# A large model kernel: attention quads of heads taken two at a time

**Profile.** How to read it: one execution, slowest core, us unless ns; L and a number is a source line. 1 busy time by engine, 2 the same in 40 slices (tenths; PEclk the granted TensorE clock), 3 DMA queues, 4 the chain that set the end, 5 groups by cost and what they waited for, 6 DMA issues and landing times.

```text
span 2548.8 us, 62925 instructions
## 1 busy us (share of the span) xinstructions
PE 2192.4 (86%) x24972; PEld 1757.2 (69%) x24972; DVE 1818.7 (71%) x4683; ACT 1150.6 (45%) x2567; POOL 1444.6 (57%) x1536
## 2 busy tenths in 40 slices
PE   5989879989899998899999786896798988997982
PEld 4866668766677666776667665885476866787972
DVE  6698778888888887888767876223889898675232
ACT  5235565356643565445455242453243433343541
POOL 3775537665567655676557665344858452514475
PEclk8999989999999999999999897998898998998996
DMA  3000000000000000000000004995000000006993
GB/s 130 5 5 1 1 1 4 4 2 1 2 3 4 3 1 2 3 5 2 1 34 2 18 2 124 300 357 172 21 23 22 14 18 5 12 26 197 353 332 97
DMA packets 98037, 147.21 MB, mean 58 GB/s; under 512 B 32017, under 2 KB 72465, under 8 KB 97489
## 3 DMA queue, kind: packets, MB, share of 16 engines
q1 hardware_dynamic: 88656, 124.55, 14.6%
q0 software_dynamic: 9088, 18.63, 2.8%
HBM read 126.56 MB, written 16.58 MB: 56 GB/s over the span
## 4 chain that ended last, share of the span: by engine, by line
PE 53%; DVE 26%; POOL 8%; issue 7%; ACT 3%; DMA 2%; SPq 1%; POOLq 0%; DVEq 0%; ACTq 0%
PE PS L999 6%; PE PS L634 5%; PE PS L1969 5%; PE PS L1953 4%; PE PS L1019 4%; PE PS L1010 3%; PE PS L1478 3%; PE PS L1472 3%; DVE z L615 2%; POOL GOT L1620 2%; PE PS L624 2%; PE PS L986 2%; DVE mx L1004 2%; DVE P L1006 2%; PE PS L1094 1%
## 5 line engine op out<-in xcount | busy, mean ns | idle before, releaser
L991 POOL TENSOR_TENSOR km<-qk,Cs 128x1024 f32<-128x1024 f32 x256 | 487.4, 1912 | 286.5 <-ACT qk L1138 166.8
L999 PE MATMUL PS<-km,qk 128*64 128x256 f32 x2048 | 293.7, 398 | 4.9 <-POOL km L991 2.6
L1982 ACT ACTIVATE wh<-PS,we 128x128 f32<-128x128 f32 x624 | 174.4, 374 | 207.1 <-PE PS L1953 206.6
L1866 POOL DMA_INDIRECT wx<-x,INV x156 | 150.0, 962 | 170.9 <-PE PS L1960 129.2
L1004 DVE TENSOR_REDUCE mx<-PS 128x8 f32<-128x512 f32 x256 | 175.6, 686 | 74.3 <-PE PS L999 73.0
L1019 PEld LDWEIGHTS PS<-V,PT 128*64 128x64 f32 x4096 | 157.2, 141 | 70.7 <-issue 26.1
L1019 PE MATMUL PS<-V,PT 128*64 128x66 f32 (+1 forms) x4096 | 182.3, 225 | 18.5 <-DVE PT L1176 10.5
L1010 PE MATMUL PS<-Cs,P 128*128 128x128 f32 x1024 | 166.5, 290 | 36.3 <-ACT P L1368 26.5
L1953 PE MATMUL PS<-wxT,we 128*128 128x128 f32 x1248 | 170.8, 285 | 18.9 <-issue 13.2
L1969 PE MATMUL PS<-we,wh 128*128 128x128 f32 x1248 | 172.9, 284 | 16.1 <-DVE wxT L1999 14.2
L1006 DVE TENSOR_TENSOR P<-PS,mx 128x512 f32<-128x512 f32 x256 | 177.0, 691 | 8.8
(11 more groups left out here) (344 smaller groups left out, 5386.9 us busy)
## 6 DMA issues: line engine op xcount, KB each, us to landing
we<-in_wf SPq DMA_DIRECT2D x78, 578.0 KB, 6.2
we<-in_wl SPq DMA_DIRECT2D x78, 578.0 KB, 6.3
yf<-wy SPq DMA_DIRECT2D x78, 64.0 KB
ys<-wy SPq DMA_DIRECT2D x78, 64.0 KB
x<-X SPq DMA_DIRECT2D x32, 128.0 KB, 2.0
R<-in_wa SPq DMA_DIRECT2D x1, 3072.0 KB, 15.0
wx<-x,INV POOLq DMA_INDIRECT x156
X<-in_x SPq DMA_DIRECT2D x4, 512.0 KB, 15.0
```

Of the source, the lines that this page charges most:

```text
L991: return e.tensor_tensor(A.km.rearrange("p (b j t) -> p b j t", b=NB, j=4), bc(v3(A.qk[:, W:2 * W], NB), 2, 4), bc(bc(masks, 1, NB), 3, 64 ...
L999: i = e.matmul(o, A.qk[:, 64 * b:64 * b + 64], A.km[:, W * b:W * b + W], not causal, True)
L1866: e.indirect_dma_start(out=WB[s].x[n_ % 2], out_offset=None, in_=x1[half_of(q)], in_offset=bass.IndirectOffsetOnAxis(ap=INV[half_of(q)][:, ...
L1982: i = e.activation(B.h[:, 128 * f:128 * f + 128], ps(s, 1)[:, 128 * f:128 * f + 128], ACT.Relu, bias=w[:, 512 + f:513 + f])
```

**Old kernel.**

| | before |
|---|---|
| median of three runs | 2546.33 us |
| profiled execution's own time | 2550.62 us |
| span of its trace | 2548.8 us |
| mean granted TensorE clock, share of full | 0.942 |
| TensorE matmul busy | 2192.4 us, 86% |
| VectorE busy | 1818.7 us, 71% |
| GpSimd busy | 1444.6 us, 57% |
| ScalarE busy | 1150.6 us, 45% |
| chain that ended last: TensorE, VectorE, GpSimd, ScalarE | 53%, 26%, 8%, 3% |

**Reference program.**

```python
def _mha(x, y, ..., causal):
    q = jnp.einsum('bsc,hcd->bhsd', xn, wq)
    k = jnp.einsum('btc,hcd->bhtd', yn, wk)
    v = jnp.einsum('btc,hcd->bhtd', yn, wv)
    a = jax.nn.softmax(jnp.einsum('bhsd,bhtd->bhst', q, k) * D ** (-0.5), axis=-1)
    if causal:                     # only the first of the two; after the softmax
        s, t = (a.shape[-2], a.shape[-1])
        mask = (jnp.arange(t)[None, :] > jnp.arange(s)[:, None]).astype(a.dtype)
        a = a * mask
    o = jnp.einsum('bhst,bhtd->bhsd', a, v)
    ...
```

**Patch.** Two quads form a pair (q = 0 and 1), and r = 0 and 1 name the lower and the upper 64 partitions. In the large attentions the ACT copies of the keys carry a mask to 32 of every 64 partitions (two copies for each quad, 512 columns in place of GpSimd's 1024), and scores contract over 64 partitions: those of the lower half (r = 0) go to the stream's first bank, those of the upper half to its second, and the instructions alternate over the four combinations of half and output half. Quads of the large attentions are projected as before; of a quad's four heads the lower half's two go with r = 0, the upper half's two with r = 1. In the small attentions GpSimd spreads the keys twice instead of four times. Turned scores are copied over the buffer they came from; for the causal large attention ScalarE does that copy, and GpSimd applies the mask ahead of the turn in place of VectorE behind it. Outputs are turned for a pair at once. The fixed orders of the engines' steps are changed with it.

```diff
+    def __init__(self, m, D, oT=None):
         n = NB * 16 * (D + 1)
         self.V = m("V", n)[:, 0:n].rearrange("p (b k h d) -> p (b k) h d", b=NB, k=8, h=2)
         self.qk = m("qk", 2 * W)[:, :]
         self.km = m("km", 4 * W)[:, :]
-        self.oT = v3(m("oT", W)[:, :], NT)
-        self.P = m("P", 2 * W)[:, :]
-        self.mx = m("mx", NA)[:, 0:NA]
-        self.sm = m("sm", NA)[:, 0:NA]
-        self.rc = m("rc", 32)[:, 0:256 // D]
-        self.PT = m("PT", 2 * W)[:, :]
+        self.oT = v3(m("oT", W)[:, :], NT) if oT is None else v3(oT, 2 * NT)
+        self.P = [m(f"P{i}_", 2 * W)[:, :] for i in range(4 if D == 8 else 2)]
+        self.mx = [m(f"mx{i}_", NA)[:, 0:NA] for i in range(2)]
+        self.sm = [m(f"sm{i}_", NA)[:, 0:NA] for i in range(2)]
+        self.rc = [m(f"rc{i}_", 8)[:, 0:8] for i in range(2)] if D == 32 else [m("rc", 32)[:, 0:32]]
...
+        def pe_turn4(e, dst, src):
+            for t in range(4):
+                i = e.transpose(dst[:, 128 * t:128 * t + 128], src[:, t, :], ID)
+            return i
+
...
+        FOUR = ((0, 0), (1, 1), (0, 1), (1, 0))
+
+        def pe_scores(e, s, A):
+
+
+            for q, i in product(range(2), range(2)):
+                for r, p in FOUR:
+                    k, b = slice(64 * r, 64 * r + 64), 2 * i + p
+                    j = e.matmul(ps(s, r)[64 * p:64 * p + 64, W * q + 128 * i:W * q + 128 * i + 128], A.qk[k, W * q + 64 * b:W * q + 64 * b + 64],
+                                 A.km[k, 2 * W * q + 128 * b:2 * W * q + 128 * b + 128], True, True)
+            return j
+
+        def pe_scores8(e, s, A, causal):
+
+            for i in range(2):
                 if causal:
+                    for r, p in FOUR:
+                        k = slice(64 * r, 64 * r + 64)
+                        e.matmul(ps(s, r)[64 * p:64 * p + 64, W * i:W * i + W], CB[k, k], bc(CB[k, 128:192], 1, 4), True, False)
+                for r, p in FOUR:
+                    k, b = slice(64 * r, 64 * r + 64), 2 * i + p
+                    j = e.matmul(ps(s, r)[64 * p:64 * p + 64, W * i:W * i + W], A.qk[k, 64 * b:64 * b + 64], A.km[k, W * b:W * b + W], not causal, True)
+            return j
+
+        def dve_softmax(e, A, r, src, dst):
+            o, S3 = own["dve"], v3(src, NA)
+            e.tensor_reduce(A.mx[r], S3, AX, ALU.max).then_inc(*o.inc())
+            e.wait_ge(*o.now())
+            return e.tensor_tensor(v3(dst, NA), S3, bc(A.mx[r], 2, 64), ALU.subtract)
+
+        def pe_turn_p(e, dst, P):
+            for k in range(4):
+                i = e.transpose(dst[:, 128 * k:128 * k + 128], P[:, 128 * k:128 * k + 128], ID)
...
+        def pe_heads(e, A, dst, r, u):
+
+            for q, i, p in product(range(2), range(2), range(2)):
+                c0, q0 = 66 * (2 * q + i), W * q + 128 * i + 64 * p
+                j = e.matmul(dst[64 * p:64 * p + 64, c0:c0 + 66], A.P[r][:, q0:q0 + 64],
+                             A.V[:, 8 * (2 * i + p) + 2 * (2 * u + q) + r, :, :].rearrange("p h d -> p (h d)"), True, True)
+            return j
+
+        def pe_heads8(e, A, dst):
+
+            for g, i, k, p in product(range(4), range(2), range(2), range(2)):
+                c0, q0 = 144 * i + 18 * (2 * g + k), W * i + 128 * k + 64 * p
+                j = e.matmul(dst[64 * p:64 * p + 64, c0:c0 + 18], A.P[2 * (g % 2) + g // 2][:, q0:q0 + 64],
+                             A.V[:, 8 * (2 * i + p) + 2 * g + k, :, :].rearrange("p h d -> p (h d)"), True, True)
+            return j
+
+        def dve_heads(e, A, r, src, sums=None):
+
+            o = own["dve"]
+            O3, O4 = src[:, 0:264].rearrange("p (a d) -> p a d", d=33), src[:, 0:264].rearrange("p (a h d) -> p a h d", h=2, d=33)
+            e.reciprocal(A.rc[r], O3[:, :, 32] if sums is None else sums).then_inc(*o.inc())
+            e.wait_ge(*o.now())
+            return e.tensor_tensor(A.oT[:, :, 64 * r:64 * r + 64].rearrange("p a (h d) -> p a h d", d=32), O4[:, :, :, 0:32],
+                                   bc(v3(A.rc[r], 4), 3, 32), ALU.mult)
...
+            for u in range(2):
+                for r in range(2):
+                    g = 2 * u + r
+                    k = slice(128 * g, 128 * g + 128)
+                    if r and u:
+                        e.wait_ge(*sig.at(G, "a_on", a, u - 1, 1))
+                        pe_turn4(e, ps(s, 1), A.oT).then_inc(*sig.inc(G, "a_oTp", a, u - 1))
+                        yield
+                    if u:
+                        e.wait_ge(*(sig.at(G, "a_oF", a, u - 1) if r else sig.at(G, "a_on", a, u - 1, 0)))
+                    else:
+                        e.wait_ge(*(sig.at(G, "m_vD", a) if r else sig.at(G, "m_vA", a)))
+                    e.matmul(ps(s, r)[:, 0:W], w_a(pf + "_wq")[:, k], B.zx, True, True)
+                    e.matmul(ps(s, r)[:, W:2 * W], w_a(pf + "_wk")[0:KY, k], B.zy[0:KY, :], True, True).then_inc(*sig.inc(G, "a_qk", a, g))
+                    yield
+                e.wait_ge(*sig.at(G, "m_qk", a, 2 * u))
+                e.wait_ge(*sig.at(G, "m_qk", a, 2 * u + 1))
+                pe_scores(e, s, A).then_inc(*sig.inc(G, "a_s", a, u))
+                yield
+                for r in range(2):
+                    e.wait_ge(*(sig.at(G, "a_ex", a, u, r) if a else sig.at(G, "a_mk", u, r)))
+                    pe_turn_p(e, ps(s, r), A.P[r]).then_inc(*sig.inc(G, "a_pT", a, u, r))
+                    yield
+                for r in range(2):
+                    e.wait_ge(*sig.at(G, "a_pt", a, u, r))
+                    pe_heads(e, A, ps(s, r), r, u).then_inc(*sig.inc(G, "a_ops", a, u, r))
+                    yield
+            e.wait_ge(*sig.at(G, "a_on", a, 1, 1))
+            pe_turn4(e, ps(s, 1), A.oT).then_inc(*sig.inc(G, "a_oTp", a, 1))
+            yield
+            e.wait_ge(*sig.at(G, "a_oF", a, 1))
...
+        def act_qk(e, s, G, a, g):
+
+            A, r = XB[s].at, g % 2
+            km = A.km[:, 2 * W * r:2 * W * r + 2 * W].rearrange("p (b j t) -> p b j t", b=NB, j=2)
+            e.wait_ge(*sig.at(G, "a_qk", a, g))
+            if g >= 2:
+                e.wait_ge(*sig.at(G, "a_s", a, 0))
+            e.activation(A.qk[:, W * r:W * r + W], ps(s, r)[:, 0:W], ACT.Copy)
+            for j in range(2):
+                i = e.activation(km[:, :, j, :], v3(ps(s, r)[:, W:2 * W], NB), ACT.Copy, scale=c("m64", j, j + 1))
+            i.then_inc(*sig.inc(G, "m_qk", a, g))
             yield
...
+            yield from act_qk(e, s, G, a, 0)
+            yield from act_qk(e, s, G, a, 1)
+            for u in range(2):
+                for r in range(2):
+                    e.wait_ge(*sig.at(G, "a_p", a, u, r))
+                    e.activation(A.P[r], A.P[r], ACT.Exp, scale=32 ** -0.5).then_inc(*sig.inc(G, "a_ex", a, u, r))
+                    yield
+                for r in range(2):
+                    e.wait_ge(*sig.at(G, "a_pT", a, u, r))
+                    e.activation(A.P[r], ps(s, r), ACT.Copy).then_inc(*sig.inc(G, "a_pt", a, u, r))
+                    yield
+                if not u:
+                    yield from act_qk(e, s, G, a, 2)
+                e.wait_ge(*sig.at(G, "a_oTp", a, u))
+                e.activation(B.oF[:, 2 * W * u:2 * W * u + 2 * W], ps(s, 1), ACT.Copy).then_inc(*sig.inc(G, "a_oF", a, u))
+                yield
+                if not u:
+                    yield from act_qk(e, s, G, a, 3)
             e.wait_ge(*sig.at(G, "m_zT", a, 1))
...
+            for u in range(2):
+                for r in range(2):
+                    e.wait_ge(*sig.at(G, "a_s", a, u))
+                    dve_softmax(e, A, r, ps(s, r), A.P[r]).then_inc(*sig.inc(G, "a_p", a, u, r))
+                    yield
+                for r in range(0 if a else 2):
+                    e.wait_ge(*sig.at(G, "a_ex", a, u, r))
+                    e.tensor_reduce(A.sm[r], v3(A.P[r], NA), AX, ALU.add).then_inc(*sig.inc(G, "a_sum", u, r))
+                    yield
+                for r in range(2):
+                    e.wait_ge(*sig.at(G, "a_ops", a, u, r))
+                    if not a:
+                        e.wait_ge(*sig.at(G, "a_sum", u, r))
+                    dve_heads(e, A, r, ps(s, r), None if a else A.sm[r]).then_inc(*sig.inc(G, "a_on", a, u, r))
+                    yield
...
-            for g in range(4):
-                e.wait_ge(*sig.at(G, "m_qk", a, g))
-                pool_km(e, A, c("m32")).then_inc(*sig.inc(G, "m_km", a, g))
+            for u, r in product(range(0 if a else 2), range(2)):
+                e.wait_ge(*sig.at(G, "a_sum", u, r))
+                e.tensor_tensor(v3(A.P[r], NA), v3(A.P[r], NA), bc(c("later"), 1, NA), ALU.mult).then_inc(*sig.inc(G, "a_mk", u, r))
                 yield
...
-            for g in range(4):
-                e.wait_ge(*sig.at(G, "m_km", y, g))
-                e.wait_ge(*(sig.at(G, "a_pt", y, g - 1) if g else sig.at(G, "n_v", y)))
+            for h in range(2):
+                e.wait_ge(*sig.at(G, "m_km", y, h))
+                if h:
```

(146 more changed lines are left out.)

183 lines of the change are left out of this document (50 added, 133 removed), and 25 rows, old and new, of the table STEPS.

**Outcome.** Change in run time: -6.9%.

| | before | after |
|---|---|---|
| median | 2547.53 us | 2374.83 us |
| ratio, 95% interval | | 0.9315 [0.9277, 0.9353] |
| span of the trace | 2548.8 us | 2366.8 us |
| TensorE busy | 2192.4 us | 2017.6 us |
| VectorE busy | 1818.7 us | 1704.2 us |

The kernel is 173 us faster, twice what was forecast. Three windows of the trace after, cut where the stages end: the first with the delta rule and the two large attentions, the second with the first small attention, the third with the rest. The columns are those of the earlier trace rows.

The account below looks back on a forecast made before the run. The prediction took TensorE to bound the kernel: scores would lose about 147 of 293.7 us, of which 55 to 60%, 83 us, reaches the end, giving 2463 us, range 2400 to 2540.

Parts of the forecast that it names:

- Four corners of the array work at once: Attention scores: with four corners running at once, about 147 us of 293.7 go, 65 to 75 in the first stage.
- 55 to 60% of that reaches the end: Whole kernel: of the 147 us off scores, 83 us reach the end, given TensorE waits, VectorE queueing and fewer interleaving points.
- GpSimd hardly holds TensorE up (2.6 us): Attentions' key masking, 487 us on GpSimd: gone from large, halved in small; mostly shortens a stream's chain.
- TensorE bounds the kernel where the change acts: TensorE busy 1120 of first 1250 us, 236 of 280 in first small attention, 427 of 510 in the second's stretch.
- Slower if contracted halves do not run side by side: Attention scores stay at 293.7 us, longer ScalarE and mask chain costs some 25 us, ending at 2570 us; 0.12 chance.
- ScalarE's longer part of the chain: Two masked key copies per quad, 50 to 100 us in all; with the mask chain some 25 us in the slower case.
- The range, 2400 to 2540 us: Whole kernel: range around the predicted 2463 us, with 0.78 chance of faster by over 0.5%.

**Why the prediction was wrong.**

The main cause of a gain twice the forecast: the change takes most of the key masking off GpSimd, a step in every stream's chain, and the forecast, which priced TensorE's time alone, had it at nothing. In the kernel before, shortening that masking alone, from 1.91 to 0.62 us for three quads in four, took 85 us off. With the change kept whole but for the four corners of the array (scores contracted over all 128 partitions) the kernel took 2445 us, 108 us less than before; the four corners bring the other 70 us, to 2375. That the masking is worth its 85 us inside the changed kernel too was not measured by itself.

- *Four corners of the array work at once, and the scores take half the time, 147 us less.* Right in size: 293.7 became 145.2 us, and the causal bias, which the sum left out, 19.4 in place of 40.9. But the corners are only 111 us of it: with all 128 partitions contracted and the rest of the change in place the scores took 256.6 us. The other 37 us came with the rest of the change, which issues the scores of two quads in one row.
- *55 to 60% of that reaches the end, 83 us.* Near for this part: the four corners, added last, took 119 us off scores and bias, and 70 us of it, 59%, reached the end. But the share is not the same everywhere. With half of the score columns left out of the kernel before, scores and bias lost 116 us and only 22 were won: the mean granted clock fell from 0.942 to 0.915, other matmuls took longer, TensorE's busy time fell by no more than 58 us, and its idle time rose from 356 to 396 us. With the key masking short as well, the same cut was worth 45 us; there the busy time fell by 81 us, at a clock down from 0.948 to 0.932.
- *GpSimd hardly holds TensorE up (2.6 us), so taking its masking away mostly shortens a stream's chain.* This is the step that failed. The chain was named and priced at nothing, since the table of waits put 2.6 us beside the masked keys. That table names only the releaser of a wait right in front of an instruction. What the masking cost showed elsewhere: in waits for other steps (TensorE's waits for normalizations fell from 24.8 to 13.7 us with the short masking, those for the exponentials of the small attentions from 26.5 to 18.4), and as VectorE instructions that ran long while GpSimd worked (two normalizations, 0.33 us each at best, took 2.59 us together beside one masking of 2.07). With the masking shortened, VectorE's unchanged instructions took 1738 us in place of 1819 and TensorE's idle time fell from 356 to 300 us. With GpSimd occupied again by work that nothing waits for, the kernel took 2497 us and 56 of the 85 us stayed: early keys seem the larger part, occupation the smaller. That work came in shorter pieces than the old masking, so this split is rough.
- *TensorE bounds the kernel where the change acts.* Half of the truth. Between the traces before and after, 175 of the 182 us are TensorE's busy time and 7 its idle time. But with TensorE's work untouched and the masking short, its idle time alone fell by 56 us of 356: some of the 14% of the span in which it waited could be won, and the forecast took them as given.
- *Slower if contracted halves do not run side by side, 2570 us.* The run with only two corners at work is this very case: 2445 us. ScalarE's longer part of the chain, priced at 25 us there, showed no cost that outweighs GpSimd's relief.
- *The range, 2400 to 2540 us.* It missed by 25 us at its lower end. With the masking's 85 us, as measured alone, the sum would have come to 2378 us. That this lies so near the measured 2375 is in part luck, for the other pieces named below are not in that sum, and the parts need not add.

What is not separated: what makes up the 108 us of the change without its four corners. If the masking brings 85 of them, as alone, some 23 are left; but TensorE's busy time fell by 71 us in that run, 51 of them in scores and bias, where the short masking alone took 19 off. VectorE's masking copies (44.8 us busy, gone), two quads for each round and turned scores kept in place are in it, and ScalarE's masked key copies (107 us busy, new) stand against it; none of them was tried alone.

**What to carry to other kernels.**

A wait table prices a wait, not a step: before a step of another engine is priced at the few microseconds that the busiest engine waits for it, ask whether it stands in every stream's chain and which VectorE instructions run long beside it. The spread of one small instruction (170 ns at the median, 1771 at the longest) is a quick sign of the latter. And a cut of the busiest engine's work is worth less than its size, by an amount that has to be measured in place: here cuts of 116 to 119 us in the same matmuls were worth 22, 45 and 70 us, depending on what else stood in the kernel, and part of what was lost went to a lower granted clock and not to waits.

**What the hardware showed beside.**

Matmuls in the lower and in the upper half of the contracted partitions overlap even when they are not issued alternately. With all of the lower half first, 16 records of 256 columns took 1.11 us, as with alternation (1.09), where all 128 contracted partitions took 1.95; 32 records of 128 columns took 1.59 us against 1.10 and 1.97. So, by these lengths, records of one half were already running while those of the other were still under way, over eight records, and only partly over sixteen. The Trainium skill, TensorEngine Tiling (Array Packing), section "Key Properties", says that tiles work independently and can load weights and multiply in parallel. These rows agree, with 1.09 us for four corners against 1.95 for two.

Taking matmul columns away can lower the granted clock: with half of the scores left out of the kernel before, the mean between 1300 and 2530 us was 0.87 in place of 0.91, and part of the saved time was so given back. With the short key masking in place the same cut took the mean of the whole span from 0.948 to 0.932.
